# Moving small work between VectorE and GpSimd around two attention stages, and dividing by the softmax sum after the weighing

### Which function is being tuned?

```python
# layer 0: masked cross attention, residual, norm, feed-forward
att = softmax(causal_mask((x@Wq.T+bq) @ (ctx@Wk.T+bk).T / sqrt(32))) @ (ctx@Wv.T+bv)
n0  = layer_norm(att + x) * g + b
y   = gelu(n0@W1.T+b1) @ W2.T + b2 + n0
# layer 1: masked self attention over 2048, cross attention over 77, feed-forward
y   = y + proj(self_attention(layer_norm(y)))
y   = y + proj(cross_attention(layer_norm(y), ctx))
out = y + gelu(layer_norm(y)@fc.T+b) @ proj.T + b
```

### What does the change do?

In the first attention the exponentials go to the transposes undivided. The division is done by VectorE on the 128x512 rows behind the weighing, and GpSimd's multiplication of the 128x1232 exponentials is gone there. The transposes then wait for the exponentials alone, and the pipeline is one step shorter. In both cross attentions the low parts of the feed-forward's early weights go from VectorE to GpSimd, one step later; those of x in the first attention too, while in the second they stay on VectorE at another place. `split_h` runs one step later. In the self attention GpSimd makes both rows of minus one. The second tile of x is loaded ahead of the value weights.

```diff
@@ FeedForward.gpsimd
-        pool.wait_ge(self.w_lo_made, self.EARLY)
         for i in range(self.EARLY, 2 * FT):
             self.lo_w(pool, i)
@@ stage_self, gpsimd
+                pool.wait_ge(const_made, 2)
+                for u in range(2):
+                    pool.memset(raw32(ks[STACK:STACK + 1, u]), -1.0).then_inc(minus_set, 1)
+                    pool.wait_ge(minus_set, u + 1)
@@ stage_self, vector
-                dve.memset(raw32(ks[STACK:STACK + 1, 0]), -1.0).then_inc(ones_set, 1)
...
                 for i in BEFORE:
                     read(i)
-                dve.memset(raw32(ks[STACK:STACK + 1, 1]), -1.0).then_inc(ones_set, 1)
@@ stage_self, tensor
-                    if h == 0 and g == first_unit[1, 0]:
-                        wait(pe, ones_set, 3)
+                    if h == 0 and k == 0 and q == 0 and w < 2:
+                        pe.wait_ge(minus_set, w + 1)
...
-                pe.wait_ge(ones_set, 2)
+                pe.wait_ge(ones_set, 1)
@@ stage_attend
-    TT2 = TS + 2
+    TT2 = TS + 2 if enter else TS + 1
...
-    LOADS = {33: (0, 1), 34: (2, 3), 35: (4, 5), 36: (6, 7), 37: (8, 9), 38: (10, 11), 39: (12,)} if enter else \
-        {22: (0, 1, 2, 3), 25: (4,), 29: (5, 6, 7, 8), 33: (9, 10), 34: (11, 12)}
-    SPLITS = {34: (0, 1), 35: (2, 3), 36: (4, 5), 37: (6, 7), 38: (8, 9), 39: (10, 11, 12)} if enter else \
+    LOADS = {34: (0, 1), 35: (2, 3), 36: (4, 5), 37: (6, 7), 38: (8, 9), 39: (10, 11), 40: (12,)} if enter else \
+        {23: (0, 1, 2, 3), 26: (4,), 30: (5, 6, 7, 8), 34: (9, 10), 35: (11, 12)}
+    SPLITS = {34: (0, 1), 35: (2, 3), 36: (4, 5), 37: (6, 7), 38: (8, 9), 39: (10, 11), 40: (12,)} if enter else \
...
-    X_SPLITS = {32: (0, 1), 33: (2, 3)} if enter else {18: (0,), 19: (1,), 20: (2,), 21: (3,)}
+    X_SPLITS = {32: (0, 1, 2, 3)} if enter else {18: (0,), 19: (1,), 20: (2,), 21: (3,)}
+
+    DRAIN = max(NT + T3, NT + TS + 4)
@@ sync
         load_x(0)
+        load_x(1)
         if not enter:
             load_values()
-        for m in range(1, XR):
+        for m in range(2, XR):
@@ gpsimd, in each step
-            if live(s - TI):
+            if enter and live(s - TI):
                 normalize(s - TI)
             if not enter and live(s - T3):
                 norm_out(s - T3)
+            if not enter:
+                for kt in X_SPLITS.get(s - 1, ()):
+                    ff.lo_x(pool, 0, kt)
+            for i in SPLITS.get(s - 1, ()):
+                ff.lo_w(pool, i)
             if live(s - TA):
                 scale_left(s - TA)
@@ vector, leave_rows of the first attention
+                dve.wait_ge(inverse_done, m + 1)
+                dve.tensor_tensor(y2[:, m % 2, :].rearrange("p (h d) -> p h d", h=H),
+                                  row_p[:, :].rearrange("p (h d) -> p h d", h=H),
+                                  inverse[:, m % 2, :].unsqueeze(2).to_broadcast([P, H, DH]),
+                                  ALU.mult).then_inc(divided, 1)
+                dve.wait_ge(divided, m + 1)
                 dve.wait_ge(res_loaded[m % 2], (m // 2 + 1) * 16)
-                dve.tensor_tensor(y2[:, m % 2, :], row_p[:, :], res[:, m % 2, :], ALU.add).then_inc(y2_done, 1)
+                dve.tensor_tensor(y2[:, m % 2, :], y2[:, m % 2, :], res[:, m % 2, :], ALU.add).then_inc(y2_done, 1)
@@ vector, in each step
+            if 0 <= s - NT - TS - 1 < 4:
+                ff.split_h(dve, 0, s - NT - TS - 1)
...
             if live(s - TS):
                 lower(s - TS, 1)
+            if enter:
+                for kt in X_SPLITS.get(s - 1, ()):
+                    ff.lo_x(dve, 0, kt)
...
-            for kt in X_SPLITS.get(s, ()):
-                ff.lo_x(dve, 0, kt)
-            for i in SPLITS.get(s, ()):
-                ff.lo_w(dve, i)
-            if 0 <= s - NT - TS < 4:
-                ff.split_h(dve, 0, s - NT - TS)
@@ tensor
         def turn(m, half):
-            if half == 0:
+            if half == 0 and enter:
                 pe.wait_ge(probs_done, m + 1)
+            if half == 0 and not enter:
+                pe.wait_ge(exp_done, m + 1)
```

More of the change, by code:

```diff
@@ L790, in stage_self @@
         ones_set = st.sem("ones_set")
+        minus_set = st.sem("minus_set")
         part_loaded = [st.sem(f"part_loaded{i}") for i in range(NQ)]
@@ L1326, in stage_attend @@
     else:
+        divided = st.sem("divided")
         gained = st.sem("gained")
@@ L1520, in _ @@
                 norm_out(s - T3)
+            if not enter:
[3 more added lines that the diff above has]
+                ff.lo_w(pool, i)
             if live(s - TA):
                 scale_left(s - TA)
+        for s in range(NT + T3, NT + T3 + 2):
+            for i in SPLITS.get(s - 1, ()):
+                ff.lo_w(pool, i)
         ff.gpsimd(pool, then)
@@ L1670, in _ @@
                 att_out(s - TW)
+            if s in X_SPLITS and enter:
+                act.wait_ge(entered, NT)
             for kt in X_SPLITS.get(s, ()):
-                if enter:
-                    act.wait_ge(entered, NT)
                 ff.hi_x0(act, kt)
@@ L1777, in invert @@
             dve.tensor_reduce(total[:, m % 2, :], e[:, m % ER], AX_X, ALU.add).then_inc(sum_done, 1)
-            wait(dve, probs_done, m - 1)
+            if enter:
+                wait(dve, probs_done, m - 1)
             dve.wait_ge(sum_done, m + 1)
@@ L1823, in _ @@
             values()
-        for s in range(NT + T3):
+        for s in range(DRAIN):
             if not enter and live(s - T3):
@@ L1861, in _ @@
                 leave_rows(s - TA)
-            for kt in X_SPLITS.get(s, ()):
-                ff.lo_x(dve, 0, kt)
-            for i in SPLITS.get(s, ()):
-                ff.lo_w(dve, i)
-            if 0 <= s - NT - TS < 4:
-                ff.split_h(dve, 0, s - NT - TS)
+        for j in range(DRAIN - NT - TS - 1, 4):
+            ff.split_h(dve, 0, j)
         ff.vector(dve)
```

### What does the profiler show before the change?

The page is one execution under the profiler, slowest core; times in us unless marked ns, Lnnn a source line. Parts: engine busy times, 40 slices in busy tenths (PEclk is TensorE's granted clock), DMA queues, the critical chain, the costliest instruction groups (busy, mean ns, idle before and its releaser), DMA issues. The chain is left out here.

```text
span 3726.6 us, 56382 instructions
## 1 busy us (share of the span) xinstructions
PE 3556.4 (95%) x21224; PEld 2626.1 (70%) x21224; DVE 1885.2 (51%) x3925; ACT 1449.3 (39%) x2696; POOL 1207.8 (32%) x915
## 2 busy tenths in 40 slices
PE   7998999999999979999999999978999889999999
PEld 6886888888878844445544544437888778888887
DVE  6785433333322257666666766626777633333332
ACT  5776211111222215555555555544565441111111
POOL 4775300000221103554545445455555231000000
PEclk9999999999999979999999999999999899999999
DMA  3443211111235453313312312131222131100000
GB/s 105 125 126 120 84 46 46 46 46 51 85 128 200 176 145 81 76 43 92 86 47 78 89 45 74 27 102 55 69 80 84 57 123 47 35 34 34 34 34 23
DMA packets 227363, 286.67 MB, mean 77 GB/s; under 512 B 26390, under 2 KB 110102, under 8 KB 227120
## 3 DMA queue, kind: packets, MB, share of 16 engines
q1 hardware_dynamic: 222032, 275.52, 24.5%
q10 hardware_dynamic: 5088, 7.87, 0.8%
HBM read 173.49 MB, written 109.31 MB: 76 GB/s over the span
## 5 line engine op out<-in xcount | busy, mean ns | idle before, releaser
L1033 ACT ACTIVATE sa_pt<-sa_sc 128x512 f32<-128x512 f32 (+3 forms) x1280 | 607.8, 537 | 484.4 <-PE sa_sc L1097 478.6
L993 DVE TENSOR_REDUCE sa_part_max<-sa_mp 128x1 f32<-128x512 f32 x768 | 482.4, 682 | 155.4 <-PE sa_mp L1085 154.8
L1085 PE MATMUL sa_mp<-sa_ks,sa_qs 96*128 96x512 f32 (+3 forms) x1280 | 476.0, 391 | 28.4 <-DMA sa_qs<-qk 15.1
L1097 PE MATMUL sa_sc<-sa_qs,sa_ks 97*128 97x512 f32 (+3 forms) x1280 | 491.3, 402 | 7.9 <-ACT sa_pt L1033 5.6
L1097 PEld LDWEIGHTS sa_sc<-sa_qs,sa_ks 97*128 97x128 f32 x1280 | 238.8, 190 | 297.1 <-ACT sa_pt L1033 152.1
L1085 PEld LDWEIGHTS sa_mp<-sa_ks,sa_qs 96*128 96x128 f32 x1280 | 247.6, 194 | 120.4 <-DVE sa_part_max L993 55.1
L996 DVE CUSTOM_DVE_ANT_0 sa_scrap<-sa_mp,sa_mask_row 128x128 bf16<-128x128 f32 (+3 forms) x512 | 235.0, 486 | 175.6 <-PE sa_mp L1085 172.0
L332 ACT ACTIVATE b_ff_act_out<-b_banks,cols 128x512 f32<-128x512 f32 x128 | 88.3, 690 | 578.5 <-PE b_banks L82 578.5
L951 POOL TENSOR_TENSOR sa_acc<-sa_acc,sa_pt 128x1024 f32<-128x1024 f32 x128 | 301.7, 2381 | 20.9 <-ACT sa_pt L1033 20.0
L332 ACT ACTIVATE a_ff_act_out<-a_banks,cols 128x512 f32<-128x512 f32 x128 | 88.2, 689 | 554.0 <-PE a_banks L82 554.0
L338 DVE CAST b_ff_h_hi<-b_ff_act_out 128x512 fp32r<-128x512 f32 x128 | 73.4, 573 | 451.6 <-ACT b_ff_act_out L332 451.6
(11 more groups left out here) (243 smaller groups left out, 7761.7 us busy)
## 6 DMA issues: line engine op xcount, KB each, us to landing
sa_ks<-qk SPq DMA_DIRECT2D x90, 256.0 KB, 4.1
sa_qs<-qk SPq DMA_DIRECT2D x90, 256.0 KB, 4.6
a_ff_raw<-norm_t SPq DMA_DIRECT2D x64, 256.0 KB, 5.0
qk<-a_ff_w_hi SPq DMA_DIRECT2D x12, 1024.0 KB, 4.2
qk<-a_ff_w_lo SPq DMA_DIRECT2D x12, 1024.0 KB, 6.5
a_x_raw<-in_x_t SPq DMA_DIRECT2D x32, 256.0 KB, 3.8
a_res<-in_x SPq DMA_DIRECT2D x32, 256.0 KB, 3.8
y_a<-a_normed SPq DMA_DIRECT2D x32, 256.0 KB, 2.1
```

The costliest lines, as they stand in the source:

```text
L993: dve.tensor_reduce(found, mp[:, i % MP, 0:width], AX_X, ALU.max).then_inc(item_read, 1)
L1033: act.activation(pt[:, g % PT, h, start:CH], sc[:, (g * HG + h) % SC, start:CH], ACT.Exp, scale=SCALE).then_inc(exp_done, 1)
L1085: pe.matmul(mp[:, i % MP, 0:width], qs[0:STACK, n % QR, h, t * P:t * P + P], ks[0:STACK, u, h, block_ * CH:block_ * CH + width], start=Tru ...
L1097: pe.matmul(sc[:, (g * HG + h) % SC, start:CH], ks[0:STACK + 1, u, h, k * P:k * P + P], qs[0:STACK + 1, n % QR, h, start:CH], start=True, ...
```

### How long did it take before?

| what | value |
|---|---|
| time, median of 3 (lowest, highest) | 3731.71 us (3730.39, 3735.24) |
| the profiled execution's own time | 3728.4 us |
| span of the profile | 3726.6 us |
| PE busy | 3556.4 us (95%) |
| VectorE (DVE) busy | 1885.2 us (51%) |
| ScalarE (ACT) busy | 1449.3 us (39%) |
| GpSimd (POOL) busy | 1207.8 us (32%) |
| PE busy in 300 to 360 us (end of the first attention) | 43.64 of 60 us |
| PE busy in 1336 to 1380 us (start of the self attention) | 22.00 of 44 us |
| PE busy in 2926 to 3012 us (end of the second attention) | 66.80 of 86 us, granted clock 0.78 |

### What happened to the run time?

Run time went down by 1.2%.

The changed kernel takes 3686.49 us (3684.69 to 3690.18, 4 runs) against 3731.05 us (3729.08 to 3735.24, 4 runs) for the kernel before: a ratio of 0.988, with a 95% interval of 0.9863 to 0.9897, so 44.6 us less. The two profiled executions are the fastest of before (3728.4 us, span 3726.6) and the slowest of the four of after (3690.18 us, span 3688.4). So they lie 38.2 us apart and not 44.6, and it is these 38.2 us that the traces can place.

The account below looks back on a forecast made before the run. PE was taken to bound the kernel, so only its idle time could be won: 12 + 5 + 6 + 8 + 2 = 33 us, and 3731.7 - 33 gives about 3699 us, range 3685 to 3715.

Parts of the forecast that it names:

- the steps of the first attention: Middle of the first attention: a step of about 9.3 us becomes about 8.85 us, some 12 us over 27 free steps.
- the earlier x: At the start of the kernel: loading x earlier gives 2 us.
- the drain: End of the first attention, PE idle 16 of 60 us: fewer splits on VectorE and one step less give 5 us.
- the self attention: First memset hides behind loads; the second, 6.88 us, stands between VectorE's maxima while PE waits 5.8 us: 6 us gained.
- the second attention: At its end PE waits 13.7 us in four steps for VectorE's exponents: about 7 us gained, perhaps 1 us more of clock.
- A loop between VectorE and GpSimd: Middle of the first attention: VectorE's inverse, GpSimd's 2.25 us product and scale hold PE back; VectorE waits 16.0 us.
- Moving the low parts to GpSimd relieves VectorE: Drain of the first attention: VectorE is relieved of splits, counted within the drain's 5 us.
- The way to slower: First attention: VectorE becomes the bound, 32 steps grow 0.7 us or more, ending near 3742 us; slower by over 0.2%: 0.02.

### Why was the prediction right, and where its terms were off?

3699 us was forecast, within 3685 to 3715, with a chance of 0.93 for faster; 3686.49 us was measured, 1.5 us inside the lower end. The traces place 38.2 us of gain where 33 were summed up. The terms were off by more than that, in both directions: the steps of the first attention and the earlier x gave 4.3 us less than forecast, the drain, the self attention and the second attention 10.2 us more, so that the sum came out this close is in part luck.

- *A loop between VectorE and GpSimd holds the first attention, and taking GpSimd's 2.25 us product out of it frees the step.* Right, and this is the main cause of the measured outcome. With the division put back on GpSimd, and with it the step of depth, the kernel took 3722.89 us, 35 us more than the changed kernel (both compared with the kernel before). With the step of depth put back and the division left on VectorE it took 3696.57 us, 9 us more, so some 26 us are the division's place alone. That is more than the 19.2 us that the first attention gained over the kernel before, as the early low parts stayed on GpSimd when the division went back to it, and lengthen the loop there: one further GpSimd operation of 1.28 us made a step 1.24 us longer (9.27 to 10.51 us), which is what a loop through GpSimd does; in the kernel before GpSimd's product waited for VectorE's inverse and VectorE for GpSimd's scale, and the step took 9.28 us. Without the product it takes 8.78 us, of which PE is busy 8.45 us.
- *A step goes from 9.3 to about 8.85 us, 12 us over 27 steps.* The mechanism was right and the term was mis-sized: the queries' stretch shrank by 8.9 us (279.4 to 270.5). Plain steps did better than forecast (9.28 to 8.77 us), but those that also carry an early part for the feed-forward stop at 9.04 us, and the first five steps had taken only 7.56 to 8.78 us before, of which the first two now take 8.85 and 8.72 us.
- *The drain gives 5 us, from fewer splits on VectorE and one step less.* Mis-sized, and with a wrong share: it gave 10.3 us (53.6 to 43.3). With only the old depth put back it took 50.5 us, so the shorter pipeline is 7.2 us of it. With only the low parts back on VectorE it took 43.2 us, so the splits are nothing of it. Which part of the change gives the other 3 us was not isolated.
- *Moving the low parts to GpSimd relieves VectorE.* The forecast counted this in the first attention's drain alone. It held in the steps, and only behind the division's move. With the division on VectorE and the low parts put back there as well, the queries' stretch took 275.1 us against 270.5, so the low parts' move is worth 4.6 us in the steps; with the product on GpSimd it costs, as the stage's last store then came 12.7 us later than in the kernel before.
- *The second memset stands among the maxima: 6 us; the first hides behind the loads.* Right. The self attention got 7.7 us shorter, and with both memsets put back on VectorE it was 7.0 us longer again, with PE's wait of 6.22 us back behind a 6.88 us memset. Of the difference up to 2.8 us can be scatter between traces; the clock has a share too. It stood at 0.50, its lower level, for the first 25.6 us of the scores in all three traces, and over the next 20 us the mean was 0.53 before, 0.75 in the changed kernel and 0.60 with the memsets put back.
- *The second attention's last steps give 4 x 1.8, about 7 us, and 1 us of clock.* The cause was right, the idle time was put somewhat too high (5.2 us), the clock's share far too small (5.6 us). The stretch gained 11.2 us, and 10.2 us went when the low parts were put back on VectorE, with the loads and splits around them. Over three steps with the same 276 products PE was busy 38.73 us at a mean granted clock of 0.76 before and 33.10 us at 0.92 after, so 5.6 us came from more time at 2.4 GHz instead of 1.2 GHz, beside 5.2 us less idle time (13.3 to 8.1 us). The Trainium skill ("TensorE: Matmul & The Clock Gate", section "Part 1: The HAM clock gate") says that the throttled clock is the default and that activity releases it; the trace agrees in that the same products ran at 0.76 with idle gaps of up to 3.8 us and at 0.92 with gaps of up to 2.3 us.
- *The earlier x gives 2 us.* About right. It gave 0.8 us between the two traces (27.8 to 27.0 us for the first low part of the queries); the six other traces of kernels with the early x have it at 25.8 to 26.7 us, so 1 to 2 us. No run isolated it.
- *The way to slower: VectorE, 79% busy, becomes the bound with its added operation, every step grows by 0.7 us, and the kernel ends near 3742 us.* It did not happen, though VectorE rose to 94% busy and the added work was dearer than the 0.69 us that was reckoned: the addition, now with both operands in SBUF, took 1.22 us in the median and up to 1.74 beside GpSimd. With the quotient kept in PSUM, which brought every addition down to 0.69 us and took 12.3 us off VectorE's busy time in 230 us, the steps stayed at 8.77 and 9.04 us and the kernel took 3689.85 us, no less than the changed one. VectorE's extra time filled waits (for the high part of the queries from ScalarE it waited 21.6 us in 60 to 300 us before, 0.5 us in 60 to 290 after) and was not on the path. The forecast's own figure for this way is loose: 32 steps at 0.7 us are 22 us, which ends near 3742 us only if about half of the other 21 us of gains stand.

### What carries over to other kernels?

When two engines hand work back and forth within a step, add up the loop in the timeline, and not the busy shares: in the middle of the first attention GpSimd, busy 71%, set the step of the kernel before, and VectorE, busy 94%, doesn't set that of the changed one. Before work is moved to an engine that looks free, ask whether it lies in such a loop, and take something out of it first; here the low parts on GpSimd ended the first attention 12.7 us later than before without the division's move, and with it they took 4.6 us off its steps. At the end of the second attention, where PE waits in every step, the waits taken away paid twice, once as idle time (5.2 us) and once as clock (5.6 us).

### What did the runs show of the hardware?

- A VectorE addition of 128x512 f32 with both operands in SBUF took 0.69 us at the least and up to 1.74 us beside GpSimd, and GpSimd's operation on the same shape 1.73 instead of 1.28 us. In the changed kernel's timeline they end in turn:

```profile
186.99 1.29 POOL L1491 TENSOR_TENSOR a_normed<-a_normed,a_rows 128x512 f32<-128x512 f32 x1
187.09 1.73 DVE L1817 TENSOR_TENSOR a_y<-a_y,a_res 128x512 f32<-128x512 f32 x1
188.24 1.73 POOL L302 TENSOR_TENSOR a_ff_x_lo<-a_ff_raw,a_ff_x_hi 128x512 fp32r<-128x512 f32 x1
```

  VectorE ends 0.54 us after GpSimd's first operation has (188.82 against 188.28), GpSimd's second 1.15 us after VectorE. With the quotient kept in PSUM, so that one operand came from there, the addition took 0.69 us in all 32 cases and GpSimd's operation 1.28 us. The Trainium skill ("SBUF — State Buffer", section "Who interferes with whom") says that a VectorE instruction with two SBUF inputs contends with a GpSimd instruction that reads SBUF, and that one with at most one SBUF input, outside the two-port modes, does not; the changed kernel's trace agrees with the first, at up to 1.74 us, and the trace with the quotient in PSUM with the second, at 0.69 us throughout.
- GpSimd sets a row of one partition and 8192 f32 about as fast as VectorE: two in 13.90 us in the changed kernel, 6.95 us each, against 6.88 us each on VectorE, which shows 1.76 us of issue ahead of each.
